# First graph layer: 512-column sums with the parts kept side by side, row statistics folded into the stored row, two steps moved to ScalarE, and another order of the end

## The chip, the cores and the metric

The kernel runs on one core of a Trainium2 chip. The metric is the device time of one execution in microseconds (us). Before the change it was executed three times: median 959.99 us, from 959.45 to 960.51. A profiled execution of the same kernel took 958.73 us, and its trace spans 956.9 us of these. The engines are PE (TensorE, matmuls), DVE (VectorE), ACT (ScalarE), POOL (GpSimd) and SP (SyncE, which here only issues DMAs).

## The reference, cut to what matters

`x` is 4096 x 256, `adj` is a 4096 x 4096 matrix of zeros and ones with a full diagonal.

```python
deg = max(row sums of adj, 1)
# layer 0
dinv = rsqrt(deg);  a_norm = dinv * (adj + I) * dinv      # dinv is a column: both factors scale the row
h0 = relu((a_norm @ x + x) @ W + b)
x1 = layernorm(x + h0)
# layer 1, on x1
attn_a, attn_b = sigmoid(concat(adj @ x1, x1) @ Wa.T + ba), the same with Wb, bb
h = x1 @ W_sa;  s_left = h @ a_l;  s_right = h @ a_r
e = adj * exp(-leaky_relu(s_left[:, None] + s_right[None, :], 0.01))
x_a = (e / (rowsum(e) + 1e-5)) @ h
x_b = adj @ (x1 @ W_gcnb) + b_gcnb
out = layernorm(x1 + sigmoid(attn_a * x_a + attn_b * x_b))
```

All of it is needed in nearly full fp32 precision. TensorE is fed fp32r operands, which hold only the high part of a value, so each value is kept as a high part and a low part, and products are summed over the parts.

## The kernel before, in words

**Opening (0 to 41 us).** `x` is transposed and multiplied by `W` (`turn_x`, `project`); the product z, as high and low part beside each other, stays in SBUF as `X[:, tile, 0:D | D:2D]`.

**First layer (41 to 314 us).** It runs over 32 tiles of 128 rows. Each engine has its own program, and the order on an engine is the order in which its code stands; semaphores join them. For tile m:

- SP loads four quarters of the tile's rows of `adj` (`raw`, 512 KB each), each into one buffer of its own.
- ACT turns them into bytes (`to_bytes`, L677, four times 1024 columns, with row sums for the degree), and copies the transposed words out of PSUM in two halves (`copy_words`, L683).
- PE transposes the packed words (`turn`, L1255, two halves of four), and sums the neighbours of the tile before (`sum_unit`, L1267): four units of 8 source tiles, each with two matmuls of 256 columns, one for the high and one for the low part, added in one PSUM area.
- DVE unpacks bytes into fp32r weights (`to_float`, L917, four times 1024 columns, one buffer for each unit). It then finishes the row: `combined` (L929, L933), `moments` (L939, L942), `normed` (L959 to L968: normalise, shift, high part, low part), and four row dots (`dot`, L948) with vectors `VB` for the scores and gates of the second layer.
- POOL computes degrees (L544 to L549), the reciprocal standard deviation (`norm_scale`, L554, L556), the tile's own term (`own_z`, L567 to L574) and column 128 of the stored row (`fix`, L581, L584). Every stored row is shifted by a fifteenth of its element 128, and that column carries ones in its place.

How the tiles stand to each other is set by the code order, for each engine's body of tile m:

| engine | order in the body of tile m |
|---|---|
| ACT | `to_bytes` 0, 1 of m; `copy_words` first half of m-1; `to_bytes` 2, 3 of m; `copy_words` second half of m-1 |
| PE | `turn` both halves of m; `sum_unit` 0 to 3 of m-1 |
| DVE | `combined` m-2; `to_float` 0 of m; `moments` m-2; `to_float` 1 of m; `normed` m-2; `to_float` 2 of m; two dots of m-2; `to_float` 3 of m |
| POOL | degrees m; `norm_scale` m-2; `own_z` m; `fix` m-2 |

`to_float` 0 and 1 of m wait for the first half of `copy_words` of m, 2 and 3 for the second. `to_float` u of m also waits until PE is through with unit u of m-1. The second `turn` of m waits for the second half of `copy_words` of m-1. `to_bytes` 0 of m waits for the degrees of m-2.

**Second layer (314 to 940 us).** Eight blocks of 512 rows, 32 steps each. A step has ten matmuls of 512 columns; ACT, DVE and POOL make its operands (`step`, `high`, `low`). The output rows of a block are finished during the next one (`weights`, `gated_sum`, `residual`, `normalise`).

**End (940 to 957 us).** The last block's rows are finished in four tiles (`part_A`, `part_E`, `logits4`, `gates4`, `sums4`, `scaled4`, `gated4`, `tanh4`, `residual4`, `normed4`). The bias row is added with a matmul of one row in plain fp32 (L1436).

Of the kernel before, what the change touches and what calls it, by code (L numbers as in the profile page):

```python
# [5 lines left out]
ALU = mybir.AluOpType  # L6
# [26 lines left out]
SHIFT = 1.0 / 15.0  # L33
FOLD = -1.0 / 240.0
TILE0 = 8
# [7 lines left out]
def two_layer_graph_kernel(nc, x, adj, W0, b0, Wsa, asa, Wg, bg, Wa, ba, Wb, bb, out):  # L43
# [17 lines left out]
    with ExitStack() as ctx:  # L61
# [29 lines left out]
        consts = keep("consts", [P, 5], F32)  # L91
# [4 lines left out]
        rstd = keep("rstd", [P, 2], F32)  # L96
        lg = keep("lg", [P, 2, 2], F32)
# [49 lines left out]
        ones4, _, at = sb("ones4", [P, P], F32, at=at)  # L147
        w4, _, at = sb("w4", [P, TPB, D], F32, at=a_X)
# [71 lines left out]
        s_af0 = sem("s_af0")  # L220
        s_mm = sem("s_mm")
# [28 lines left out]
        s_shift = sem("s_shift")  # L250
        s_foldc = sem("s_foldc")
# [84 lines left out]
        LATE_STEP = 13  # L336
        LATE_TILES = (NG - 2) * PACK
        SL_STEP = 11
# [11 lines left out]
        def _(sp):  # L350
# [114 lines left out]
            xs_in(3, 3)  # L465
            stream(NT + 4, 0)
            xs_in(4, 4)
# [42 lines left out]
            res_out(last - 1, TPB - 1)  # L510
            sp.wait_ge(s_step, NT * (NB - 1))
            for t in range(TPB):
                sp.dma_start(xe4[:, t, :], x1_dram[rows_of(last + t, t), :]).then_inc(s_xe4, 16)
            for t in range(TPB):
# [10 lines left out]
        def _(pool):  # L525
            pool.memset(ident[:, :], 0.0).then_inc(s_const, 1)
            pool.memset(ones[:, :], 1.0).then_inc(s_const, 1)
            for c, v in enumerate((-0.5, -1.0, EPS_NORM, 1.0, 0.0)):
                pool.memset(consts[:, c:c + 1], v).then_inc(s_const, 1)
            pool.wait_ge(s_const, 7)  # L530
# [44 lines left out]

            def fix(m, i):
# [10 lines left out]
            def tile(m, t):  # L587
                if there(m):
                    degrees(m, t)
                if there(m - 2):  # L590
                    norm_scale(t % 2, s_c0, TILE0 * (m - 2) + AGGR0, s_rstd0, m - 2)
# [25 lines left out]
            for k in range(NT):  # L617
                low(k, k)
                if k == 5:
                    norm_scale(1, s_c0, TILE0 * (NT - 1) + AGGR0, s_rstd0, NT - 1)  # L620
                if k == 9:
# [24 lines left out]
            pool.memset(ones4[:, :], 1.0).then_inc(s_one4, 1)  # L646
# [3 lines left out]
            for t in range(TPB):  # L650
                pool.wait_ge(s_xl4, 1 + t)
                pool.tensor_scalar(xe4[:, t, D:2 * D], xe4[:, t, D:2 * D], 0.5, None, ALU.add).then_inc(s_xl4, 1)
                pool.wait_ge(s_xl4, 2 + t)
                pool.tensor_tensor(xe4[:, t, 0:D], xe4[:, t, 0:D], xe4[:, t, D:2 * D], ALU.add).then_inc(s_x4, 1)
            for t in range(TPB):
                pool.wait_ge(s_mv4, t + 1)
                pool.tensor_tensor(vr4[:, t:t + 1], mv4[:, t, 1:2], consts[:, 2:3], ALU.add).then_inc(s_vr4, 1)
# [4 lines left out]
                if t < TPB - 1:  # L662
                    pool.wait_ge(s_nv4, t + 1)
                    pool.wait_ge(s_rs4, t + 1)
                    pool.tensor_tensor(nm4[:, t, 1:2], nm4[:, t, 0:1], rs4[:, t:t + 1], ALU.mult).then_inc(s_nm4, 1)

        @block.scalar
        def _(act):
# [22 lines left out]

            def z_high(q):
# [791 lines left out]
```

## Time and profile before

| | us |
|---|---|
| median of three runs | 959.99 |
| profiled execution, device time | 958.73 |
| its span in the trace | 956.9 |
| PE busy | 941.2 (98%) |
| DVE busy | 690.7 (72%) |
| ACT busy | 667.8 (70%) |
| POOL busy | 572.0 (60%) |

Busy time counts the instructions of an engine. Matmuls are pipelined and their ends are modelled, so a busy PE need not be at its peak: the distance from start to start says more. The share of the chain that ended last is the time in which an engine or line held up everything behind it. Start times below are us from the start of the span.

### The profile page before, as it was taken

The numbers are of one execution on the slowest core, as the hardware profiler recorded it, in microseconds if no ns is written. First come the engines' busy times: TensorE is split into PE (matmuls) and PEld (weight loads), VectorE is DVE, ScalarE is ACT, GpSimd is POOL, SyncE is SP. The second block draws the span as 40 slices with busy tenths as digits, with TensorE's granted clock in tenths as the row PEclk, the third lists the DMA queues.
The fourth block names the chain that finished last, engine by engine and source line by source line (L and its number), as shares of the span: only waits on it lengthen the run. The fifth ranks groups of instructions, "written<-read, shape, count | busy, mean of one in ns | idle before, by whom it ended". The sixth has DMA issues, their size and how long they took to land.

```text
span 956.9 us, 19742 instructions
## 1 busy us (share of the span) xinstructions
PE 941.2 (98%) x5530; PEld 835.6 (87%) x5530; DVE 690.7 (72%) x1387; ACT 667.8 (70%) x1233; POOL 572.0 (60%) x767
## 2 busy tenths in 40 slices
PE   7999999999999999999999999999999999999996
PEld 7999999999999788888888888888888888888885
DVE  4778888888888743587567657757757766875784
ACT  5876576665662787877877877777787787677773
POOL 0267667777766565565656565655555665565665
PEclk9999999999999999999999999999999999999999
DMA  9799999898885144443353333424333342434322
GB/s 315 206 326 363 367 324 296 286 301 289 291 289 166 55 171 171 176 167 135 135 208 135 116 142 114 148 104 129 128 133 130 104 164 99 154 104 148 121 93 72
DMA packets 54044, 176.42 MB, mean 184 GB/s; under 512 B 6354, under 2 KB 20466, under 8 KB 45170
## 3 DMA queue, kind: packets, MB, share of 16 engines
q1 hardware_dynamic: 54002, 175.94, 53.9%
q8 instruction: 16, 0.26, 0.1%
q14 instruction: 26, 0.21, 0.1%
HBM read 159.12 MB, written 16.79 MB: 184 GB/s over the span
## 4 chain that ended last, share of the span: by engine, by line
PE 97%; DVE 1%; DMA 1%; ACT 0%; issue 0%; SPq 0%; POOL 0%; POOLq 0%; DVEq 0%; ACTq 0%
PE bank L1267 25%; PE bank L1372 12%; PE bank L1373 12%; PE bank L1376 12%; PE bank L1357 12%; PE bank L1356 12%; PE bank L1390 4%; PE bank L1255 3%; PE bank L1307 3%; PE bank L1292 1%; DMA X_in<-in_x_dram 1%; PE bank L1429 0%; PE bank L1436 0%; DVE st L1214 0%; DVE r L1211 0%
## 5 line engine op out<-in xcount | busy, mean ns | idle before, releaser
L608 POOL TENSOR_TENSOR elo<-em,ehi 128x512 fp32r<-128x512 f32 x256 | 338.2, 1321 | 249.8 <-ACT ehi L774 249.8
L1030 DVE SCALAR_TENSOR_TENSOR em<-bank,qsr,af 128x512 f32<-128x512 f32 x256 | 191.2, 749 | 180.7 <-ACT bank L765 175.9
L1267 PE MATMUL bank<-X,af 128*128 128x256 f32 x2048 | 253.1, 284 | 0.0
L1267 PEld LDWEIGHTS bank<-X,af 128*128 128x128 f32 x2048 | 247.4, 192 | 0.0
L761 ACT ACTIVATE af<-adjw 128x512 fp32r (+1 forms) x256 | 161.3, 630 | 100.4 <-PE bank L1357 89.6
L1372 PE MATMUL bank<-ehi,xs 128*128 128x512 f32 x512 | 199.7, 390 | 1.1 <-ACT ehi L774 1.1
L1356 PE MATMUL bank<-af,xs 128*128 128x512 f32 x512 | 199.9, 390 | 0.0
L1357 PE MATMUL bank<-af,xs 128*128 128x512 f32 x512 | 199.7, 390 | 0.0
L1373 PE MATMUL bank<-ehi,xs 128*128 128x512 f32 x512 | 199.6, 390 | 0.0
L765 ACT ACTIVATE bank<-slB,nsr 128x512 f32 (+1 forms) x256 | 173.0, 676 | 5.8 <-DVE em L1030 5.8
L774 ACT CAST ehi<-em 128x512 fp32r<-128x512 f32 x256 | 155.2, 606 | 6.8 <-DVE em L1030 6.7
L1376 PE MATMUL bank<-elo,xs 128*128 128x512 f32 x512 | 157.9, 390 | 0.0
L677 ACT ACTIVATE rowb<-raw 128x1024 uint8<-128x1024 f32 x128 | 134.7, 1055 | 24.6 <-DMA raw<-in_adj_dram 16.6
L1372 PEld LDWEIGHTS bank<-ehi,xs 128*128 128x128 f32 x512 | 96.1, 188 | 22.0 <-ACT ehi L774 1.5
L1376 PEld LDWEIGHTS bank<-elo,xs 128*128 128x128 f32 x512 | 96.1, 188 | 20.4 <-POOL elo L608 0.4
L1373 PEld LDWEIGHTS bank<-ehi,xs 128*128 128x128 f32 x512 | 96.2, 188 | 20.3
L1356 PEld LDWEIGHTS bank<-af,xs 128*128 128x128 f32 x512 | 96.1, 188 | 19.9 <-DVE otA_lo L1040 1.1
L1357 PEld LDWEIGHTS bank<-af,xs 128*128 128x128 f32 x512 | 96.2, 188 | 18.4
L917 DVE TENSOR_SCALAR af<-adjw 128x1024 fp32r (+1 forms) x128 | 89.1, 696 | 23.1 <-PE bank L1267 18.9
L683 ACT COPY adjw<-bank 128x512 f32<-128x512 f32 (+1 forms) x64 | 37.0, 580 | 70.8 <-PE bank L1255 70.8
L948 DVE SCALAR_TENSOR_TENSOR bank<-u,VB 128x256 f32<-128x256 f32 x128 | 54.5, 445 | 0.0
L556 POOL TENSOR_TENSOR rstd<-vare,consts 128x1 f32<-128x1 f32 x60 | 44.3, 738 | 4.7
(143 smaller groups left out, 1057.2 us busy)
## 6 DMA issues: line engine op xcount, KB each, us to landing
raw<-in_adj_dram SPq DMA_DIRECT2D x128, 512.0 KB, 5.5
xs<-x_parts SPq DMA_DIRECT2D x64, 1024.0 KB, 4.9
x_parts<-x1p SPq DMA_DIRECT2D x32, 256.0 KB, 5.6
xe<-x_parts SPq DMA_DIRECT2D x32, 256.0 KB, 3.8
X_in<-in_x_dram SPq DMA_DIRECT2D x8, 512.0 KB, 9.3
xres<-in_x_dram SPq DMA_DIRECT2D x32, 128.0 KB, 5.5
adj_spill<-adjw SPq DMA_DIRECT2D x2, 2048.0 KB, 10.8
adjw<-adj_spill SPq DMA_DIRECT2D x2, 2048.0 KB, 9.5
```

The source lines that it names most:

```text
L608: pool.tensor_tensor(elo[:, k % EH_SLOTS, :], em[:, k % EM_SLOTS, :], ehi[:, k % EH_SLOTS, :].bitcast(F32), ALU.subtract).then_inc(s_elo, 1)
L677: act.activation(rowb[:, t % 2, q * QUARTER:(q + 1) * QUARTER], raw[:, q, :], ACT.Copy, bias=ZERO, accum_out=degq[:, t % 2, q:q + 1]).then ...
L761: act.activation(af[:, k % AF_SLOTS, :], chunk, ACT.Copy, bias=-ZERO).then_inc(s_af, 1)
L765: act.activation(e1x[0 if first else k % 2][:, :], sl, ACT.Exp, bias=nsr[:, T * PACK + b:T * PACK + b + 1], scale=SLOPE - 1.0).then_inc(s_ ...
L774: act.copy(ehi[:, (k - 1) % EH_SLOTS, :], em[:, (k - 1) % EM_SLOTS, :]).then_inc(s_ehi, 1)
L1030: dve.scalar_tensor_tensor(out=em[:, k % EM_SLOTS, :], in0=e1x[0 if first else k % 2][:, :], scalar=qsr[:, col:col + 1], in1=af[:, k % AF_ ...
L1267: ins = pe.matmul(bank[i][:, 0:D], af0[:, unit, j * P:(j + 1) * P], X[:, unit * JU + j, part * D:(part + 1) * D], start=(unit == 0 and j = ...
L1356: pe.matmul(accA[c][:, :], hi[c], a, start=(k == 0), stop=False, skip_group_check=True)
L1357: ins = pe.matmul(accA[c][:, :], lo[c], a, start=False, stop=(k == NT - 1), skip_group_check=True)
L1372: pe.matmul(accE[c][:, :], hi[c], eh, start=(k == 0), stop=False, skip_group_check=True)
L1373: pe.matmul(accE[c][:, :], lo[c], eh, start=False, stop=False, skip_group_check=True)
L1376: ins = pe.matmul(accE[c][:, :], hi[c], el, start=False, stop=(k == NT - 1), skip_group_check=True)
```

## The change

First layer:

- `sum_unit` does one matmul of 512 columns (high and low part beside each other) where there were two of 256. The two halves of the PSUM bank are added by DVE: `combined` gets one operation more.
- The last of the four `to_float` of a tile goes from DVE to ACT (`last_unit`). It stands at the head of ACT's body, two tiles late.
- The shift is folded into the normalisation: POOL's `norm_shift` computes it from the moments with two more operations on 128x1, and DVE's `row` writes the shifted row in one operation. The copy of the row into its high part goes to ACT (`row_high`), three tiles late, between the third and the fourth `to_bytes`. The low part stays on DVE (`row_low`), after `to_float` 2.
- So that dots of the shifted row give the dots of the row, the four vectors in `VB` are adjusted once ahead of tile 1 (four row sums on ACT, `fold_vectors` on DVE).

End and joins:

- The bias is added as an fp32r matmul of two rows (high and low part), prepared by POOL; the four logits and gates go in pairs; the residual is made ready by POOL (doubled input plus one) and added by POOL for three of four tiles; `part_A(3)` goes ahead of `part_E(2)`; `xe4` is loaded ahead of one output DMA.
- At the start of the second layer the last two rows' dots and parts, and the tables, go some steps later; `tile_out` of the last tile follows one more `xs` load.

```diff
 def sum_unit(m, i, unit):
-    pe.wait_ge(s_af0, UNITS * m + unit + 1)
+    if unit < UNITS - 1:
+        pe.wait_ge(s_af0, (UNITS - 1) * m + unit + 1)
+    else:
+        pe.wait_ge(s_af3, m + 1)
...
-        for part in range(2):
-            ins = pe.matmul(bank[i][:, 0:D], af0[:, unit, j * P:(j + 1) * P],
-                            X[:, unit * JU + j, part * D:(part + 1) * D], ...
+        ins = pe.matmul(bank[i][:, :], af0[:, unit, j * P:(j + 1) * P], X[:, unit * JU + j, :], ...
 # POOL
+def norm_shift(m, i):
+    pool.wait_ge(s_c0, TILE0 * m + AGGR0)
+    pool.tensor_scalar(shift[:, i:i + 1], mv[:, i, 0:1], MEAN, u[:, ONES:ONES + 1], ALU.mult, ALU.add)\
+        .then_inc(s_shift, 1)
+    norm_scale(i, s_c0, TILE0 * m + AGGR0, s_rstd0, m)
+    pool.wait_ge(s_shift, 2 * m + 1)
+    pool.wait_ge(s_rstd0, 2 * m + 2)
+    pool.tensor_scalar(shift[:, i:i + 1], shift[:, i:i + 1], rstd[:, i:i + 1], SHIFT, ALU.mult, ALU.mult)\
+        .then_inc(s_shift, 1)
 # ACT
+def row_high(m, i):
+    act.wait_ge(s_c0, TILE0 * m + 4)                      # row of m is written
+    after(act, s_x1out[i], 8 * (m - i))
+    act.copy(x1p[:, i, 0:D], u[:, :]).then_inc(s_x1h, 1)
+def last_unit(m, slot, t):
+    act.wait_ge(s_word, 2 * m + 2)
+    after(act, s_mm, UNITS * m)
+    act.activation(af0[:, 3, :] ..., adjw[...].bitcast(U8) ..., ACT.Copy, bias=-ZERO).then_inc(s_af3, 1)
-def tile(m, t, prev):
+def tile(m, t, prev, before):
+    if there(m - 2):
+        last_unit(m - 2, before, (t - 2) % TPB)
     to_bytes(m, t, 0)
     to_bytes(m, t, 1)
     copy_words(m - 1, prev, (t - 1) % TPB, 0)
     to_bytes(m, t, 2)
+    if there(m - 3):
+        row_high(m - 3, (t - 3) % 2)
     to_bytes(m, t, 3)
     copy_words(m - 1, prev, (t - 1) % TPB, 1)
 # DVE
+def row(m, t):
+    dve.wait_ge(s_shift, 2 * m + 2)
+    dve.tensor_scalar(u, u, rstd[:, i:i + 1], shift[:, i:i + 1], ALU.mult, ALU.add).then_inc(s_c0, 1)
 def normed(m, t):
-    ... normalise, shift, high part, dot 0, low part, dot 1
+    row(m, t); dot(m, t, 0); dot(m, t, 1)
+def row_low(m, t):
+    dve.wait_ge(s_x1h, m + 1)
+    dve.tensor_tensor(x1p[:, i, D:2 * D], u, x1p[:, i, 0:D], ALU.subtract).then_inc(s_x1, 1)
 def tile(m, slot, t):
     ...
     to_float(m, slot, t, 2)
+    row_low(m - 2, e)
     dot(m - 2, e, 2)
     dot(m - 2, e, 3)
-    to_float(m, slot, t, 3)
```

## Rows read from the trace of the kernel before

**Rows 1.** The page, costliest groups: the matmuls of the first layer's sums.
```profile
L1267 PE MATMUL bank<-X,af 128*128 128x256 f32 x2048 | 253.1, 284 | 0.0
```
**Rows 2.** Timeline of PE (start, us, engine, line, operation): first layer, then two steps' starts.
```profile
152.41 1.03 PE L1255 MATMUL bank<-ident,rowb 128*128 128x128 f32 x8
153.20 7.91 PE L1267 MATMUL bank<-X,af 128*128 128x256 f32 x64
...
298.59 15.60 PE L1267 MATMUL bank<-X,af 128*128 128x256 f32 x128
...
935.09 0.39 PE L1356 MATMUL bank<-af,xs 128*128 128x512 f32 x1
...
937.35 0.39 PE L1356 MATMUL bank<-af,xs 128*128 128x512 f32 x1
```
**Rows 3.** Timeline of ACT over one tile of the first layer.
```profile
153.04 0.59 ACT L683 COPY adjw<-bank 128x512 f32<-128x512 f32 x1 [2.70 <-PE bank L1255]
153.53 1.06 ACT L677 ACTIVATE rowb<-raw 128x1024 uint8<-128x1024 f32 x1
...
154.58 1.05 ACT L677 ACTIVATE rowb<-raw 128x1024 uint8<-128x1024 f32 x1
...
155.62 0.57 ACT L683 COPY adjw<-bank 128x512 f32<-128x512 f32 x1
...
161.59 0.59 ACT L683 COPY adjw<-bank 128x512 f32<-128x512 f32 x1 [2.69 <-PE bank L1255]
```
**Rows 4.** Timeline of DVE and POOL in the same tile: unpacking, moments, scale, normalised row.
```profile
153.58 0.41 POOL L544 TENSOR_TENSOR degs<-degq 128x2 f32<-128x2 f32 x1
...
154.81 0.22 POOL L547 TENSOR_SCALAR degs<-degs 128x1 f32<-128x1 f32 x1 [0.20 <-POOL degs L545]
...
155.50 0.69 DVE L917 TENSOR_SCALAR af<-adjw 128x1024 fp32r x1
...
156.11 0.42 DVE L939 BATCH_NORM_STATS2 stats<-u 128x6 f32<-128x256 f32 x1
...
156.31 0.19 POOL L549 TENSOR_TENSOR rdeg<-rdeg,consts 128x1 f32<-128x1 f32 x1
...
156.69 0.18 DVE L942 BATCH_NORM_AGGREGATE mv<-stats 128x2 f32<-128x6 f32 x1 [0.16 <-DVE stats L939]
...
156.95 0.19 POOL L554 TENSOR_TENSOR vare<-mv,consts 128x1 f32<-128x1 f32 x1 [0.45 <-DVE mv L942]
157.22 0.93 POOL L556 TENSOR_TENSOR rstd<-vare,consts 128x1 f32<-128x1 f32 x1
157.42 0.69 DVE L917 TENSOR_SCALAR af<-adjw 128x1024 fp32r x1 [0.55 <-PE bank L1267]
...
158.19 0.67 DVE L959 TENSOR_SCALAR u<-u,mv,rstd 128x256 f32<-128x256 f32 x1
```
**Rows 5.** Timeline at the last tile's predecessor, where POOL and DVE do not overlap.
```profile
310.76 0.55 POOL L556 TENSOR_TENSOR rstd<-vare,consts 128x1 f32<-128x1 f32 x1
...
311.35 0.41 DVE L959 TENSOR_SCALAR u<-u,mv,rstd 128x256 f32<-128x256 f32 x1 [0.93 <-POOL rstd L556]
```
**Rows 6.** Groups by line in the second layer: an ACT operation on 256 columns.
```profile
L821 ACT ACTIVATE w<-w 128x256 f32<-128x256 f32 x1 | 0.4, 420 | 1.7 <-DVE w L1082 1.7
```
**Rows 7.** Timeline of ACT: first half of words of tile 2.
```profile
51.15 0.56 ACT L683 COPY adjw<-bank 128x512 f32<-128x512 f32 x1
```
**Rows 8.** Busy time, granted clock (the 1.00) and DMA where the second layer starts.
```profile
314.00:318.00 4.00, 2.89 (x12) 1.54 (x11) 2.75 (x7) 3.05 (x6) 1.38 (x2) 1.00 0.01 2
```
**Rows 9.** Timeline of the end: a bias matmul, the last product, DVE's last operation.
```profile
941.00 0.69 PE L1436 MATMUL bank<-bgB,ones 1*128 1x256 f32 x2
941.63 0.39 PE L1429 MATMUL bank<-Wg_sb_hi,otA_hi 128*128 128x258 f32 x1
...
949.10 0.28 PE L1429 MATMUL bank<-Wsa_sb_hi,otE_lo 128*128 128x258 f32 x1
...
954.18 0.41 DVE L1240 TENSOR_SCALAR w<-r,mv,rs 128x256 f32<-128x256 f32 x1 [0.93 <-POOL rs L661]
```

More of the change, by code:

```diff
@@ L721, in _ @@
                     copy_words(0, slot_of(0), 0, q - 11)
+            act.wait_ge(s_prep, 9)
+            act.wait_ge(s_vb, 16 * 5)
+            for v in range(4):
+                after(act, s_vsum, v - 1)
+                act.activation(junk[:, v % 2, :], VB[:, v, :], ACT.Copy, accum_out=vfold[:, 0, v:v + 1])\
+                    .then_inc(s_vsum, 1)
             for s in range(SPILL + 1):
-                if s == SPILL:
-                    act.wait_ge(s_prep, 9)
                 for t in range(2 if s == 0 else 0, TPB):
-                    tile(s * TPB + t, t, slot_of(s - 1 if t == 0 else s))
+                    tile(s * TPB + t, t, slot_of(s - 1 if t == 0 else s), slot_of(s - 1 if t < 2 else s))
             def sl_copy(half, n, turned_sl):
@@ L745, in _ @@
             chunk_tiles(NB - 1)
-            tile(NT, 0, SLOTS - 1)
+            tile(NT, 0, SLOTS - 1, SLOTS - 1)
+            last_unit(NT - 1, SLOTS - 1, TPB - 1)
+            row_high(NT - 2, 0)
             def tables(first, last):
@@ new lines, in normed, with fold_vectors @@
+            def normed(m, t):
+                row(m, t)
+                dot(m, t, 0)
+                dot(m, t, 1)
+            def row_low(m, t):
+                i = t % 2
+                dve.wait_ge(s_x1h, m + 1)
+                dve.tensor_tensor(x1p[:, i, D:2 * D], u[:, :], x1p[:, i, 0:D].bitcast(F32), ALU.subtract)\
+                    .then_inc(s_x1, 1)
+            def fold_vectors():
+                dve.wait_ge(s_vsum, 4)
+                dve.scalar_tensor_tensor(out=vfold[:, 1, :], in0=VB[:, :, ONES], scalar=MEAN, in1=vfold[:, 0, :],
+                                         op0=ALU.mult, op1=ALU.add).then_inc(s_vfold, 1)
+                dve.wait_ge(s_vfold, 1)
+                dve.tensor_scalar(vfold[:, 0, :], vfold[:, 1, :], FOLD, None, ALU.mult).then_inc(s_vfold, 1)
+                dve.wait_ge(s_vfold, 2)
+                for v in range(4):
+                    dve.tensor_scalar(VB[:, v, :], VB[:, v, :], vfold[:, 0, v:v + 1], None, ALU.add)\
+                        .then_inc(s_vfold, 1)
+                dve.wait_ge(s_vfold, 6)
+                dve.memset(VB[:, :, ONES], 0.0).then_inc(s_vfold, 1)
+                dve.wait_ge(s_vfold, 7)
@@ L1120, in _ @@
             moments(NT - 2, a)
-            normed(NT - 2, a)
+            row(NT - 2, a)
+            dve.wait_ge(s_tabe, len(EARLY))
+            step(0, 0, True)
+            dot(NT - 2, a, 0)
+            dot(NT - 2, a, 1)
+            row_low(NT - 2, a)
+            step(1, 1, True)
             dot(NT - 2, a, 2)
             dot(NT - 2, a, 3)
-            dve.wait_ge(s_tabe, len(EARLY))
-            step(0, 0, True)
-            step(1, 1, True)
             combined(NT - 1, b)
@@ L1220, in _ @@
             gates4(0)
-            gates4(1)
             sums4(0)
@@ L1435, in part_A @@
                 product3(qA_last[t], otA_hi, otA_lo, Wg_hi, Wg_lo, t, True)
-                pe.matmul(qA_last[t][:, 0:D], ones4[0:1, :], bgB[0:1, :], start=False, stop=True,
+                pe.matmul(qA_last[t][:, 0:D], onesr[0:2, :], bias[0:2, :], start=False, stop=True,
                           skip_group_check=True).then_inc(s_qA4, 1)
```

178 lines of the change are left out of this document (106 added, 72 removed).

## The prediction

> **What bounds the kernel now.** I read the page first: its costliest groups show that the sums of the first layer never wait, 0.0 us idle ahead of 2048 matmuls [rows 1]. Then the timeline of PE [rows 2]: 8 transposes start at 152.41 and the matmuls at 153.20, so the transposes take 0.79 us. From 153.20 to 298.59 lie 17 tiles, so a tile takes 8.55 us and its 64 matmuls 7.76 us, which is 0.121 us for each 256 columns. PE sets the first layer's end, 298.59 + 2 x 7.76 = 314.1 (the last row covers two tiles without transposes between). In the second layer ten matmuls of 512 columns take 937.35 - 935.09 = 2.26 us, which is 0.226 us each.
>
> Then the timelines of the other engines over one tile, for the order in which they pass work on. ACT has room: it waits 2.7 us for PE's transposes in each tile [rows 3]. The reader is to see there where that wait stands, in front of the first half of `copy_words`, because the change puts another wait close behind it.
>
> **The sums.** 32 matmuls of 0.226 take 7.23 us, against 7.76. PE's own tile falls to 7.23 + 0.79 = 8.02 us. Over 32 tiles that would be 17 us, if PE stayed the bound. It does not, by what follows.
>
> **The new loop.** In ACT's body of tile m+1, `copy_words` first half of m is followed by one `to_bytes`, and then by `row_high` of m-2, which waits for DVE's `row` of m-2. DVE writes that row in its body of tile m, behind `to_float` 0 of m and the moments of m-2, and `to_float` 0 of m waits for that very `copy_words`. So each tile holds a closed loop through ACT, DVE and POOL that can't overlap itself. Behind the waiting `row_high` on ACT stand `to_bytes` 3, the second half of `copy_words` (for which the second `turn` of the next tile on PE waits), `last_unit`, `to_bytes` 0 and 1, and then the next first half of `copy_words`. Before, the row hung on nothing that ACT waited for.
>
> Its length, link by link:
> - `copy_words`, to its end: 0.59 [rows 3]; on to DVE 0.04, as from POOL's end at 311.31 to DVE's start at 311.35 [rows 5].
> - `to_float` 0 to the start of the moments: 156.11 - 155.50 = 0.61; from there to POOL's first operation, 156.95 - 156.11 = 0.84 [rows 4].
> - POOL's scale up to DVE's row: 158.19 - 156.95 = 1.24; two more operations on 128x1 at 0.22 each, one of them behind a wait of 0.20 [rows 4]: 0.64 more, less 0.04 for the first, which nothing keeps waiting. Together 1.84.
> - `row`, taken as the normalisation of before: 0.67 [rows 4], and 0.04 on to ACT.
> - `row_high` on 256 columns: 0.42 by the nearest row [rows 6], less 0.1, since ACT starts an operation about 0.1 ahead of the end of the one before (153.04 + 0.59 against 153.53 [rows 3]): 0.33.
> - `to_bytes` 3: 154.58 - 153.53 = 1.05. `copy_words` second half: 0.49. `last_unit` has 1024 columns as `to_bytes` has, 1.06 less 0.1, about 0.97. `to_bytes` 0 and 1: 2.10 [rows 3].
>
> The sum is 0.63 + 1.45 + 1.84 + 0.71 + 0.33 + 1.05 + 0.49 + 0.97 + 2.10 = 9.57 us. The pow on POOL took 0.93 where DVE's `to_float` 1 ran beside it, and 0.55 where nothing did [rows 4, 5]. Before, that `to_float` waited 0.55 us for PE and met the pow; in a loop of this length PE is well ahead, so it starts straight behind the moments and meets POOL's first operation. That costs again at least the 0.38 already in the sum and at most its whole 0.69, so 0 to 0.3 more. I take 0.13 and a loop of 9.7 us. The low bound has no meeting at all: pow 0.55 and row 0.41 [rows 5], 9.57 - 0.38 - 0.26 = 8.93. The high bound is 9.57 + 0.3, and 0.4 for the loop over POOL below: 10.3. All of it lies above the 8.55 of before.
>
> The Trainium skill bears on this place: its page "SBUF — State Buffer", section "Who interferes with whom", says that VectorE in a two-port mode and GpSimd share one pair of ports, that the one that starts first holds it for its whole instruction, and that the other blocks fully. The trace agrees (0.93 against 0.55). By that rule POOL's first operation waits out all of `to_float` 1, the loop is 9.87 us instead of 9.7, and the total some 5 us higher than mine.
>
> **When the loop starts and ends.** It runs from the first half of `copy_words` of tile 2, which started at 51.15 [rows 7]. The change puts four row sums of 256 columns (4 x 0.42) and two `last_unit` (2 x 0.97) in front of it on ACT, 3.6 us; some of it goes into waits for `raw`, so I take 1.9, with bounds 0 and 3.6. `fold_vectors` on DVE runs in that shadow. So the first is at 53.0, and that of tile 30 at 53.0 + 28 x 9.7 = 324.6. To the end of its second half are 6.7 us (0.63 + 1.45 + 1.84 + 0.13 + 0.71 + 0.33 + 1.05 + 0.57), then the second `turn`, 0.4, then PE sums tiles 30 and 31, 2 x 7.23: 346.2 us. Against 314.1 that is 32.1 us later. PE then idles about 1.7 us in every tile.
>
> **DVE, DMA and POOL.** DVE gives up one `to_float` (0.69) and the copy of the high part, and takes one more operation on PSUM; it is not the bound either way, so this is 0. The DMAs of a tile are the same and get more time: 0. POOL has a loop of its own: from `row` over `row_high`, `to_bytes` 3, `copy_words`, `to_float` 2, `row_low`, `fix`, the degrees of the next tile, and its scale. That is 0.71 + 0.33 + 1.05 + 0.57 + 0.04, 0.65 and 0.45 for the two on DVE (estimates from 0.69 and 0.42 [rows 4, 6]), 0.7 for `fix` (two operations and a wait), 2.9 for the degrees (153.58 to 156.50) and 1.84 + 0.13 [rows 4]: 9.4 us. It is hidden while it is shorter than the other.
>
> **The second layer's start.** PE idled 1.11 us there [rows 8]; ACT and DVE now come ahead of PE, which may give that back, and `combined` of the last tile has an operation more in front of PE's use of its bank (about 0.5), with two dots of about 0.4 ahead of it. I take 0, bounds -1 and +1. The later steps for tables and `row_high` are hidden behind 0.226 us matmuls in a stretch where PE is full: 0.
>
> **The end.** The bias matmul took 941.63 - 941.00 = 0.63 [rows 9]; in fp32r with 256 columns I put it at 0.11, half of 0.226. Four of them stand in the chain up to the last product at 949.10: 2.1 us. Behind it, 5.5 us of work on DVE, ACT and POOL lead to 954.59 [rows 9]; the pairs shorten them, and POOL, which now adds the residual and prepares the bias, may lengthen them. I take -2, bounds -3.5 and +1.
>
> **The sum** against the profiled execution: 958.7 + 32.1 - 2 = 988.8. The median of the runs was 1.3 above that execution, so **990 us**.
>
> **Rivals.**
> - **PE stays the bound.** If `row` of m-2 were written before ACT comes to `row_high`, ACT would not wait, and its work of 4 x 1.05 + 2 x 0.49 + 0.97 + 0.33 = 6.5 us would fit into a tile. The tile is 8.02 us, the first layer 17 us shorter, the total 960 - 17 - 2 = 941. It decides from a loop under 8.02 us. ACT's and DVE's idle time speak for it; the code order and a low bound of 8.93 speak against it. It is right only if I misread who waits for whom.
> - **The loop is close to 8.55** and nothing can be measured: it would need every link shorter than any row. 957 to 962.
> - **POOL's loop is the longer one.** With a pow of the degrees that meets DVE as well it goes beyond 10.3 us: 28 x 0.6 = 17 us above mine, 1007 or more.
> - **The clock.** PE idles in each tile, which it never did. Where it idled 1.11 of 4 us the granted clock was 1.00, that is 2.4 GHz [rows 8]. If it fell to 1.2 GHz, a tile would take twice 8.02 us on PE; a tenth of the layer in that state is 3 tiles, 3 x (16.0 - 9.7) = 19 us more, about 1009. The Trainium skill, page "TensorE: Matmul & The Clock Gate", section "A second HAM failure mode: psum-queue depth-cycling", tells of a kernel in which short idle stretches between groups of matmuls made the clock swing; by that rule the time is this case's 1009 or more, and the row above does not bear it out so far.
>
> **Chances.** The loop with 8.93 to 10.3 us, 970 to 1006 with the other bounds: 0.80. POOL's loop or the clock, above 1006: 0.06. No change: 0.03. PE the bound: 0.11. So slower 0.86, same 0.03, faster 0.11; a difference under 0.2% can't be told from none. The range 970 to 1006 leaves out 0.2.
>
> **What would show it.** In the profile after, the PE timeline shows 32 matmuls in about 7.2 us and then idle time before the second `turn`, released by ACT's `copy_words`; the distance from tile to tile is 9.7 us; ACT has a wait of about 3.2 us ahead of `row_high` (4.76 up to the end of the row, less 0.49 and 1.06), ended by DVE's row, and its wait for PE's transposes is gone; the second layer starts at 346; the granted clock stays at 1.00; the span behind the last step is 2 us shorter. Wrong is the prediction if PE is still without idle time in the first layer, or if ACT's wait ahead of `row_high` is short.

## The result and the profile after

The kernel after takes 1028.34 us (median of four runs, 1027.45 to 1028.91) against 959.94 us for the kernel before in the same session. The ratio is 1.0712, with a 95% interval from 1.0693 to 1.0730. The prediction was 990 us with a range of 970 to 1006. The direction was right, and the loop that it named is in the trace. The size was wrong: the change costs 68 us, not 30, because each turn of the loop takes 10.73 us where 9.7 was forecast and 10.3 was its upper bound, and because the start of the second layer, put at 0, costs 8.4 us.

The span of the profiled execution grew from 956.9 to 1026.0 us, by 69.1. The page of the kernel after, the costliest groups of the first layer:

```profile
span 1026.0 us, 17856 instructions
PE 947.7 (92%) x4502; PEld 790.2 (77%) x4502; DVE 675.5 (66%) x1323; ACT 709.4 (69%) x1303; POOL 579.2 (56%) x839
...
L1365 PE MATMUL bank<-X,af 128*128 128x512 f32 x1024 | 251.7, 405 | 0.0
...
L741 ACT CAST x1p<-u 128x256 fp32r<-128x256 f32 x32 | 13.0, 405 | 125.3 <-DVE u L1036 125.3
```

The last line is `row_high`: 13 us of work, and 125.3 us in which ACT stood in front of it for DVE's row. Before, no engine waited so long for one thing in this layer; the most was ACT's 70.8 us for PE. The waits of the kernel after from 50 to 376 us (what waits, for whom, us in total, times, longest):

```profile
ACT x1p L741 <- DVE u L1036: 119.3, 30, 6.8
...
PE bank L1351 <- ACT adjw L728: 57.4, 29, 4.0
...
POOL row_sb L590 <- DVE mv L1020: 45.8, 31, 3.5
DVE af L992 <- ACT adjw L728: 45.3, 53, 2.0
DVE u L1036 <- POOL row_sb L596: 42.5, 30, 1.5
```

PE, which never waited here before [rows 1], now waits for ACT's `copy_words` in every tile. Read as a ring it is the forecast loop: PE and DVE wait for ACT, ACT for DVE, DVE for POOL, POOL for DVE. PE's timeline shows the period; the second `turn` starts at 296.32, 307.08 and 317.89:

```profile
296.32 0.63 PE L1351 MATMUL bank<-ident,rowb 128*128 128x128 f32 x4 [2.53 <-ACT adjw L728]
296.70 7.52 PE L1365 MATMUL bank<-X,af 128*128 128x512 f32 x32
304.06 0.60 PE L1351 MATMUL bank<-ident,rowb 128*128 128x128 f32 x4
307.08 0.63 PE L1351 MATMUL bank<-ident,rowb 128*128 128x128 f32 x4 [2.42 <-ACT adjw L728]
...
317.89 0.63 PE L1351 MATMUL bank<-ident,rowb 128*128 128x128 f32 x4 [2.45 <-ACT adjw L728]
318.27 9.13 PE L1365 MATMUL bank<-X,af 128*128 128x512 f32 x32
...
328.65 0.63 PE L1351 MATMUL bank<-ident,rowb 128*128 128x128 f32 x4 [0.81 <-ACT adjw L728]
...
361.01 0.63 PE L1351 MATMUL bank<-ident,rowb 128*128 128x128 f32 x4 [2.27 <-ACT adjw L728]
361.40 14.77 PE L1365 MATMUL bank<-X,af 128*128 128x512 f32 x64
```

From `copy_words` of tile 2 to that of tile 30 (53.03 to 353.44 on ACT) a tile takes 10.73 us on average, where 8.55 stood before [rows 2]. The periods of PE's second `turn` are 10.26 to 10.28 at first, one is 12.3 (to the start at 103.37), and from 156 us on they are between 10.6 and 11.1. The tile of 12.3 us is one in which ACT started its `to_bytes` 1.47 us late.

Where the 69.1 us went, by three marks:
- The layer's last sums end at 361.40 + 14.77 = 376.2, against 298.59 + 15.60 = 314.2 [rows 2]: +62.0.
- From there to the start of the end (the first cast of the last block's sums, 1008.46 against 938.06) it took 632.3 against 623.9: +8.4.
- From that cast to the span's end 17.54 against 18.84: -1.3.

The second part is lost in its first ten microseconds. PE after its last sums:

```profile
378.74 0.47 PE L1452 MATMUL bank<-af,xs 128*128 128x512 f32 x1 [2.58 <-ACT af L836]
...
381.44 0.79 PE L1468 MATMUL bank<-ehi,xs 128*128 128x512 f32 x1 [1.53 <-ACT ehi L849]
...
384.86 0.80 PE L1468 MATMUL bank<-ehi,xs 128*128 128x512 f32 x1 [2.19 <-DVE u L1007]
...
386.73 0.63 PE L1452 MATMUL bank<-af,xs 128*128 128x512 f32 x1
387.15 0.63 PE L1453 MATMUL bank<-af,xs 128*128 128x512 f32 x1
```

The three waits are 6.3 us together, where the kernel before idled 1.11. Behind them the matmuls start 0.43 us apart instead of 0.23, up to 390.85. The busy times of that stretch (start:end, length, PE, PEld, DVE, ACT, POOL, granted clock, DMA share, GB/s) give the reason, a mean granted clock of 0.68. It was 1.00 from 376 to 379 us and 0.50, that is 1.2 GHz, from 381.4 to 390.0, after PE had fallen idle.

```profile
376.00:392.00 16.00, 9.69 (x26) 6.86 (x26) 9.52 (x21) 10.33 (x21) 7.79 (x9) 0.68 0.00 0
```

### The profile page after: what moved, and what is told of

Its sections match the earlier page's. It is cut to its first block, busy times and chain, and to the rows that moved or that the text cites. A ratio compares the mean times of both kernels' runs of the same rounds, so it can differ in the third digit from the quotient of the medians.

```text
span 1026.0 us, 17856 instructions
## 1 busy us (share of the span) xinstructions
PE 947.7 (92%) x4502; PEld 790.2 (77%) x4502; DVE 675.5 (66%) x1323; ACT 709.4 (69%) x1303; POOL 579.2 (56%) x839
## 4 chain that ended last, share of the span: by engine, by line
PE 61%; DVE 1%; POOL 0%; ACT 0%; issue 0%; POOLq 0%; DVEq 0%; ACTq 0%
PE bank L1468 11%; PE bank L1469 11%; PE bank L1472 11%; PE bank L1453 11%; PE bank L1452 11%; PE bank L1486 4%; PE bank L1525 1%; DVE bank L1026 0%; PE bank L1502 0%; DVE otA_lo L1134 0%; PE bank L1532 0%; DVE em L1124 0%; POOL rs L698 0%; POOL r L690 0%; ACT otA_hi L884 0%
## 5 line engine op out<-in xcount | busy, mean ns | idle before, releaser
L1365 PE MATMUL bank<-X,af 128*128 128x512 f32 x1024 | 251.7, 405 | 0.0
L1365 PEld LDWEIGHTS bank<-X,af 128*128 128x128 f32 x1024 | 197.8, 196 | 41.4
L992 DVE TENSOR_SCALAR af<-adjw 128x1024 fp32r (+1 forms) x96 | 67.8, 707 | 54.0 <-ACT adjw L728 45.3
L741 ACT CAST x1p<-u 128x256 fp32r<-128x256 f32 x32 | 13.0, 405 | 125.3 <-DVE u L1036 125.3
L1351 PE MATMUL bank<-ident,rowb 128*128 128x128 f32 x256 | 39.6, 279 | 57.4 <-ACT adjw L728 57.4
L1351 PEld LDWEIGHTS bank<-ident,rowb 128*128 128x128 f32 x256 | 29.5, 141 | 67.4 <-ACT rowb L722 63.4
```

Of the source, the lines that this page charges most:

```text
L1365: ins = pe.matmul(bank[i][:, :], af0[:, unit, j * P:(j + 1) * P], X[:, unit * JU + j, :], start=(unit == 0 and j == 0), stop=(unit == UNIT ...
```

## The experiments

The theory of the prediction is that the loop through ACT, closed by `row_high`'s wait, is all that holds the layer up, and that without it PE is the bound again. One rival is a second limit behind it, in DVE's own body with its wait for POOL; others are ACT's amount of work and TensorE's clock. The medians of all runs stand in the table; "tile" is the usual distance between tiles in the later part of the layer, behind 165 us.

| run | median us | ratio to before (95%) | tile us |
|---|---|---|---|
| after | 1028.34 | 1.0693 to 1.0730 | 10.8 |
| high part on DVE | 999.72 | 1.0401 to 1.0436 | 9.8 |
| no wait for the row | 989.97 | 1.0291 to 1.0326 | 9.5 |
| moments first | 1012.10 | 1.0527 to 1.0562 | 10.4 |
| before, 512-column sums only | 980.57 | 1.0199 to 1.0233 | 9.3 |
| high part a tile later | 991.54 | 1.0325 to 1.0360 | 9.5 |
| the same, moments first | 993.86 | 1.0344 to 1.0379 | 9.7 |
| later start of the high part at the join | 1025.62 | 1.0679 to 1.0715 | 10.8 |
| own term behind the row | 1012.74 | 1.0544 to 1.0580 | 10.2 |
| high part later, short scale | 964.78 | 1.0040 to 1.0073 | 8.6 |
| 512 sums, last unit on ACT | 968.54 | 1.0077 to 1.0110 | 8.9 |
| the same, high part on ACT | 965.02 | 1.0049 to 1.0083 | 8.6 |
| short scale, own term beside PSUM work | 953.30 | 0.9910 to 0.9956 | 8.15 |
| the same, and the join | 950.85 | 0.9881 to 0.9925 | 8.15 |

### Is it the loop through ACT?

**High part on DVE.** From the kernel after, `row_high` goes from ACT and DVE makes the high part itself.

```diff
-                if there(m - 3):
-                    row_high(m - 3, (t - 3) % 2)
...
 def row_low(m, t):
...
+                dve.tensor_copy(x1p[:, i, 0:D], u[:, :]).then_inc(s_x1h, 1)
```

> The changed kernel with the high part of the row copied by DVE again, just ahead of row_low, and no row_high on ACT. Loop theory: what holds the first layer is that ACT waits for DVE's row between two copies of words on which that row itself hangs. Without it PE is the bound again: a tile takes 8.0 to 8.3 us (10.3 to 10.8 now), no wait of PE for copy_words, total 945 to 955. Rival, work: ACT has too much with last_unit and its own waits; then a tile stays near 10 us or over, total over 1000. Rival, clock: TensorE at the lower clock in part of the tiles sets the pace; then a tile stays over 9 us.

**No wait for the row.** `row_high` stays where it is, with its duration, and copies the bias row instead of the tile's row, so that there is nothing to wait for; the stored high part comes from other data.

```diff
-                act.wait_ge(s_c0, TILE0 * m + 4)
...
-                act.copy(x1p[:, i, 0:D], u[:, :]).then_inc(s_x1h, 1)
+                act.copy(x1p[:, i, 0:D], b0B[:, :]).then_inc(s_x1h, 1)
```

> The changed kernel with row_high left on ACT with its place and size, but copying the bias row b0B, which is ready, instead of the row: the stored high part is wrong data, and ACT no longer waits for the row. Loop theory: as in e1, a tile takes 8.0 to 8.3 us and the total is 943 to 955, since the 0.4 us of the copy fit into ACT's idle time. Rival, work: a tile stays at 10 us or more, since ACT's work is the same to the instruction.

Both expectations missed, 999.72 and 989.97. In the second the wait on ACT is gone and the span falls from 1026.0 to 988.2: the loop through ACT holds 37.8 of the 69.1 us, and 31.3 stay without it. By the same three marks these are +26.0 in the layer, whose last sums end at 340.2, +6.6 behind it and -1.3 at the end. In the first, DVE has the copy to do as well, and a tile takes 9.8 us instead of 9.5. ACT's amount of work is not the cause, since the second kernel has it all, and neither is the clock: from 110 to 300 us the granted clock is 1.00 in both. Two waits of the kernel without a wait for the row, from 50 to 330 us, show who took its place:

```profile
DVE u L1035 <- POOL row_sb L596: 44.3, 29, 1.5
...
PE bank L1364 <- DVE af L991: 26.4, 25, 1.6
```

PE waits for `to_float` 2 on DVE, and DVE stood 1.5 us in every tile in front of its row for POOL. That is the second limit, and with it the step "it is not the bound either way, so this is 0" of the prediction falls.

**High part a tile later.** The same question with the real data: ACT makes the high part behind the `last_unit` of the next body, when the row is long written.

```diff
                     last_unit(m - 2, before, (t - 2) % TPB)
+                if there(m - 4):
+                    row_high(m - 4, t % 2)
...
-                if there(m - 3):
-                    row_high(m - 3, (t - 3) % 2)
...
+            row_high(NT - 3, 1)
             row_high(NT - 2, 0)
```

> The changed kernel with row_high on ACT one body later, right behind last_unit (row_high of m-4 in the body of m), so that the next copy of words no longer hangs on it. Revised theory, two loops: with ACT's loop gone, DVE's own row of work with its wait for POOL is the bound, as in e2: from row to row 9.4 to 9.7 us (dots, to_float 2, row_low, dots, three operations of combined, to_float 0, moments, to_float 1, 1.5 us of waiting for POOL's scale, row 0.93). Total 985 to 995. First theory (one loop, then PE): 8.0 to 8.3 a tile, 945 to 955.

991.54 us, inside what was expected, and within 2 us of the kernel without the wait.

### What makes DVE's body so long?

**512-column sums only.** The kernel before, with nothing changed but the sums and the operation more in `combined`.

```diff
-                    for part in range(2):
-                        ins = pe.matmul(bank[i][:, 0:D], af0[...], X[:, unit * JU + j, part * D:(part + 1) * D],
+                    ins = pe.matmul(bank[i][:, :], af0[...], X[:, unit * JU + j, :],
...
+                dve.scalar_tensor_tensor(out=ui, in0=sums[:, 0:D], scalar=rdeg[:, t, 0:1], in1=ui, ...)
```

> The kernel before with one part of the change alone: sums as 32 matmuls of 512 columns, and one more operation in combined. If 512-column matmuls cost 0.226 to 0.23 us and DVE (7.5 us busy of 8.55, 8.0 with the added operation) keeps up, a tile takes 8.0 to 8.1 us and the total is 943 to 947. If DVE becomes the bound, a tile takes 8.2 to 8.5 us and the total is 948 to 960.

It missed both ranges, the upper one by more than 20 us: 980.57, slower than before. Its first tiles are PE's 8.15 us apart, and from about the seventh on PE stops in the middle of the sums. Its PE timeline (the starts of `turn`, and one tile in full):

```profile
83.09 1.03 PE L1258 MATMUL bank<-ident,rowb 128*128 128x128 f32 x8
...
91.24 1.03 PE L1258 MATMUL bank<-ident,rowb 128*128 128x128 f32 x8
...
108.88 1.03 PE L1258 MATMUL bank<-ident,rowb 128*128 128x128 f32 x8
109.67 3.88 PE L1269 MATMUL bank<-X,af 128*128 128x512 f32 x16
114.19 3.94 PE L1269 MATMUL bank<-X,af 128*128 128x512 f32 x16 [0.64 <-DVE af L917]
117.98 1.03 PE L1258 MATMUL bank<-ident,rowb 128*128 128x128 f32 x8
```

DVE had been ahead of PE and used its lead up. The reader can see this coming in the kernel before, in the busy times of the layer's middle (same columns as above):

```profile
110.00:300.00 190.00, 190.00 (x1604) 189.98 (x1603) 168.15 (x447) 116.69 (x221) 137.34 (x268) 1.00 0.88 293
```

168.15 of 190 is 7.57 us of DVE work in a tile of 8.55. With the added operation of 0.48 it is 8.05 already, and in the run with 512-column sums about 1.1 us of idle time that nothing covers comes on top: 0.7 for POOL's scale and 0.16 for the moments among them. In the kernel before, DVE did not wait for POOL in this stretch; its `to_float` 1 waited about 0.5 us for PE instead. So DVE's body is about 9.15 us, above the 8.02 that PE was to reach and above the 8.55 of before; the tiles are 9.1 us early in the layer and 9.3 later.

**Moments first**, once from the kernel after and once from the kernel with the high part a tile later: the moments go ahead of `to_float` 0, so that both `to_float` lie beside POOL's scale.

```diff
-                to_float(m, slot, t, 0)
                 if there(m - 2):
                     moments(m - 2, e)
+                to_float(m, slot, t, 0)
```

> The changed kernel with the moments of row m-2 ahead of to_float 0 of m on DVE: only the order is other. Loop theory: the moments no longer hang on the first copy of words, but the loop closes through DVE over the second one: to_float 2 (0.61), row_low, two dots and three operations of combined (2.9 in all), moments to POOL 0.98, POOL 2.06, row 1.06, row_high 0.31, to_bytes 1.05, copy_words 0.56 and 0.25 on to DVE: some 9.7 us a tile, 1.0 us less than in the looped part now, total 990 to 1010. Rival, work: nothing changes, 1028.

> e5 with the moments ahead of to_float 0 on DVE, so that two unpackings (0.61 + 0.69) lie between the moments and the wait for POOL instead of one. Two-loop theory: the wait of 1.5 us falls to about 0.7, a tile takes 8.6 to 8.9 us, the total is 962 to 972. If it is DVE's amount of work and not its wait that bounds, nothing changes against e5.

1012.10 and 993.86 us: the first missed 990 to 1010 by 2 us, the second missed 962 to 972 and is 2.3 us slower than without the edit. In the first the span fell by 13.8, 0.5 us in a tile, where 1.0 was expected; the ring was counted with POOL's scale at 2.06 us, and it takes 2.69 (248.77 to 251.46). In the second nothing was gained, although one more `to_float` lies between the moments and the wait. That is what its rival, DVE's amount of work, had forecast, but the trace shows why the wait did not shrink. DVE and POOL there:

```profile
167.45 1.29 DVE L993 TENSOR_SCALAR af<-adjw 128x1024 fp32r x2 [0.15 <-issue]
167.52 1.28 POOL L590 TENSOR_SCALAR row_sb<-mv,u 128x1 f32<-128x1 f32 x1 [0.33 <-DVE mv L1021]
...
169.89 0.27 POOL L596 TENSOR_SCALAR row_sb<-row_sb,rstd 128x1 f32<-128x1 f32 x1 [0.20 <-issue]
170.19 0.93 DVE L1037 TENSOR_SCALAR u<-u,rstd,row_sb 128x256 f32<-128x256 f32 x1 [1.44 <-POOL row_sb L596]
```

POOL's operation on 128x1, the same kind as the 0.27 below it, takes 1.28 us, exactly while the two `to_float` run, and 1.21 to 1.29 in the first kernel too. The wait for POOL is 1.44, against 1.52 without the edit. The Trainium skill, "SBUF — State Buffer", section "Who interferes with whom", says that VectorE in a two-port mode and GpSimd lock each other out for whole instructions; by that rule, the trace agrees (1.28 against 0.27). So these unpackings cannot hide POOL's latency here.

**Own term behind the row.** POOL's own term of the next tile waits until DVE has written the row. It costs POOL a wait.

```diff
                 if there(m - 2):
                     norm_shift(m - 2, t % 2)
+                    pool.wait_ge(s_c0, TILE0 * (m - 2) + 4)
                 if there(m):
                     own_z(m, t)
```

> The changed kernel with one wait more on POOL: its own term for tile m starts behind DVE's row of m-2, not beside it. If the row takes 0.93 us because POOL's addition starts 0.04 us after it on the same port, it takes 0.41 now, the loop is 0.5 us shorter (10.2 to 10.3 a tile in the looped part) and the total is 1012 to 1016. If the row's time is its own (two scalars by pointer), or POOL's lateness closes another loop, the total is 1028 or more.

1012.74 us, inside the expected range. The row of the kernel after and of this kernel, each with POOL's operation that started beside or behind it:

```profile
303.95 0.93 DVE L1036 TENSOR_SCALAR u<-u,rstd,row_sb 128x256 f32<-128x256 f32 x1 [1.53 <-POOL row_sb L596]
303.99 0.73 POOL L577 TENSOR_TENSOR pre<-X 128x256 f32 x1
```

```profile
303.06 0.41 DVE L1037 TENSOR_SCALAR u<-u,rstd,row_sb 128x256 f32<-128x256 f32 x1 [1.53 <-POOL row_sb L596]
...
303.88 0.76 POOL L577 TENSOR_TENSOR pre<-X 128x256 f32 x1 [0.85 <-DVE u L1037]
...
303.98 0.95 DVE L1027 SCALAR_TENSOR_TENSOR bank<-u,VB 128x256 f32<-128x256 f32 x1
```

The row falls from 0.93 to 0.41, the value of [rows 5], and 28 x 0.52 = 14.6 us account for most of the 15.7 that the span lost. The collision itself is not gone; it now hits the second dot, which takes 0.95 and lies outside the loop through ACT.

### Two other ways to split the work, from the kernel before

**512 sums, last unit on ACT.** The kernel with 512-column sums, with the fourth unpacking on ACT behind the first `copy_words`.

```diff
                 copy_words(m - 1, prev, (t - 1) % TPB, 0)
+                last_unit(m - 2, before, (t - 2) % TPB)
...
-                to_float(m, slot, t, 3)
```

> e4 (the kernel before with 512-column sums) with the fourth unpacking on ACT, behind the first copy of words of the tile after. In e4 a tile took 9.15 us, held by DVE. Theory (DVE's serial row of work): 0.61 to 0.69 us less, 8.4 to 8.6 us a tile, total 955 to 965. If PE is the bound then: 8.15 a tile, 947 to 950. If ACT's extra work closes a loop: 965 or more.

**The same, high part on ACT**, one body later and with the shift as its bias; the low part stands behind the dots on DVE.

```diff
+                if there(m - 4):
+                    row_high(m - 4, t % 2)
...
-                dve.tensor_scalar(x1p[:, i, 0:D], ui, shift[:, i:i + 1], None, ALU.add).then_inc(s_c0, 1)
```

> e10 with the high part of the row on ACT as well, but one body later (row m-4 in the body of m, between the second to_bytes and the first copy of words), with the shift as its bias, and the low part on DVE behind the dots. DVE has 0.46 us less; no copy of words hangs on a row that hangs on it. Theory: PE is the bound again at 8.15 us a tile (32 x 0.23 + 0.79), 12 us less than before in 31 tiles, total 946 to 952. If DVE still bounds: 8.3 to 8.5 a tile, 953 to 960. If the place of the copy on ACT closes a loop: over 960.

968.54 missed 955 to 965, and 965.02 missed 946 to 952. They take 0.37 and 0.25 us from the tile (9.26, 8.89 and 8.64 on average), where they take an unpacking of 0.69 us and a high part of 0.35 or more from DVE. I had again counted work and not how much longer the rest gets when it meets POOL: in the second, a `to_float` 2 of 1.22 us instead of 0.69 stood beside POOL's own term. Why the first gave only 0.37 of its 0.69 us was not looked into further; its `to_float` 2 is 0.68.

### Taking the second limit away

**High part later, short scale.** From the kernel with the high part a tile later. POOL computes only the variance and its pow; DVE makes the summand from the mean during the pow, and the row becomes (u + summand) times the reciprocal deviation.

```diff
-                pool.tensor_scalar(shift, mv, MEAN, u[:, ONES], ALU.mult, ALU.add)
                 norm_scale(i, s_c0, TILE0 * m + AGGR0, s_rstd0, m)
-                pool.tensor_scalar(shift, shift, rstd, SHIFT, ALU.mult, ALU.mult)
...
+                dve.scalar_tensor_tensor(out=shift, in0=mv, scalar=MEAN, in1=u[:, ONES], ALU.mult, ALU.add)
+                dve.tensor_scalar(shift, shift, SHIFT, None, ALU.mult)
-                dve.tensor_scalar(u, u, rstd, shift, ALU.mult, ALU.add)
+                dve.tensor_scalar(u, u, shift, rstd, ALU.add, ALU.mult)
```

> e5 (row_high one body later) with POOL's scale short again: POOL does its two operations of before, DVE makes the summand in two operations on 128x1 while it waits, and the row is (u + summand) * scale. Two-loop theory: DVE's wait for POOL falls from 1.5 to 0.2 to 0.9 us, two small operations (0.5 with their waits) are added, so a tile takes 8.8 to 9.4 instead of 9.6 us and the total is 970 to 985, still slower than before since the row, a dot and to_float 2 keep meeting POOL's own term on the port. If the amount of DVE work alone bounds, it is no faster than e5 (991).

964.78 us, better than the forecast range. DVE's wait for POOL fell from 1.5 to 0.53 us, and the tile by 0.9. What was left were the two collisions with POOL's own term, here in this kernel:

```profile
168.45 0.75 DVE L1039 TENSOR_SCALAR u<-u,row_sb,rstd 128x256 f32<-128x256 f32 x1 [0.53 <-POOL rstd L566]
...
170.26 1.22 DVE L985 TENSOR_SCALAR af<-adjw 128x1024 fp32r x1
```

**Own term beside PSUM work.** POOL's body gets another order, so that the own term stands beside `combined`, which reads PSUM.

```diff
+                if there(m - 3):
+                    norm_shift(m - 3, (t - 3) % 2)
                 (degrees of m)
-                if there(m - 2):
-                    norm_shift(m - 2, t % 2)
-                if there(m):
-                    own_z(m, t)
-                if there(m - 2):
-                    fix(m - 2, t % 2)
+                if there(m - 3):
+                    fix(m - 3, (t - 3) % 2)
+                if there(m - 1):
+                    own_z(m - 1, (t - 1) % TPB)
```

> e9 with POOL's own term moved: in POOL's body the order is scale of m-3, degrees of m, fix of m-3, own term of m-1, so that its three operations on 256 columns (2.5 us) run beside DVE's combined and moments, which read PSUM or one operand, and not beside the row, a dot and to_float 2. Theory (the port shared with POOL is the rest of DVE's lateness): in e9 the row took 0.75, the second dot 0.61 and to_float 2 1.22, where 0.41, 0.46 and 0.69 are their times alone; with some 1.0 us less than 8.55 DVE no longer bounds, PE does at 8.15 a tile, and the total is 948 to 957. If the amount of DVE's work bounds, or the collision only moves to to_float 0 and the scale, a tile stays at 8.5 and the total at 962 to 968.

953.30 us, inside the expected range, and faster than before by 0.4 to 0.9%. PE is the bound again; its `turn` starts 8.15 us apart. DVE and POOL in one tile of it:

```profile
169.74 0.48 DVE L999 SCALAR_TENSOR_TENSOR u<-bank,rdeg,pre 128x256 f32<-128x256 f32 x1
170.08 0.74 POOL L577 TENSOR_TENSOR pre<-X 128x256 f32 x1 [0.19 <-issue]
170.26 0.48 DVE L1002 SCALAR_TENSOR_TENSOR u<-bank,rdeg,u 128x256 f32<-128x256 f32 x1
...
171.23 0.91 DVE L987 TENSOR_SCALAR af<-adjw 128x1024 fp32r x1
171.68 1.05 POOL L584 TENSOR_TENSOR pre<-pre,b0B 128x256 f32<-128x256 f32 x1
...
174.34 0.41 DVE L1041 TENSOR_SCALAR u<-u,row_sb,rstd 128x256 f32<-128x256 f32 x1 [0.52 <-POOL rstd L566]
```

The two operations of `combined` keep their 0.48 beside POOL's 0.74; one operand of each is in PSUM and one in SBUF. The row is at 0.41. `to_float` 2 is at 0.69, where it was 1.22. One collision is left, the `to_float` of 0.91 with the last operation of the own term. The edit also puts POOL's scale ahead of the degrees, but DVE's wait for it stayed at 0.52, so the gain is that of the shorter operations.

### The join

**Later start of the high part at the join**, from the kernel after, and the same edit on the last kernel: `row_high` of tile 30 goes behind the first step of the second layer.

```diff
-            row_high(NT - 2, 0)
...
                 step(k, ...)
+                if k == 0:
+                    row_high(NT - 2, 0)
```

> The changed kernel with the high part of the last row but one (row 30) copied by ACT behind the first step of the second layer instead of ahead of it. PE's wait of 2.6 us for ACT's first operand there should go, and with less idle time the stretch at the lower clock behind it (ten matmuls in 4.1 us instead of 2.3) shortens: total 3 to 7 us less, 1021 to 1025. If DVE's lateness alone sets that start, 0 to 2 us.

> e12 with the high part of row 30 copied by ACT behind the first step of the second layer. In e9 PE idled 2.5, 0.7 and 2.2 us there and ran its next ten matmuls at half the clock. If DVE and ACT are in time in the first layer, this start costs no more than before (1.1 us of idle time) and the total is 942 to 950; if the start stays late for DVE's sake, 950 to 956.

1025.62 us in the first case, 2.7 less than the kernel after and 0.6 above what was expected. PE's wait for ACT's weights is gone, but the two others grew, from 1.53 to 2.48 us for ACT's `ehi` and from 2.19 to 2.54 us for DVE, and the lower clock behind them stayed. 950.85 us in the second, 2.5 less than without it and 0.85 above the expected range. It is the fastest kernel of this study, 0.75 to 1.2% faster than before. Its first layer ends 9 us earlier than before, its join still costs 3.6 us more, and the end gives about 1.

## Why the prediction was right or wrong

- **"The sums", nearly right.** 32 matmuls were put at 0.226 us each, 7.23; they take 7.36 (296.70 to 304.06), 0.230 each. PE's own tile is 8.15, not 8.02. It doesn't matter in a loop that others set; it is 4 us for the rival in which PE is the bound.
- **"The new loop", right in mechanism.** Its waits are in the trace: PE idle ahead of the second `turn`, released by `copy_words`, and ACT's wait ahead of `row_high` ended by DVE's row, 3.90 us where about 3.2 was forecast.
- **"When the loop starts", right.** The first `copy_words` of tile 2 starts at 53.03; 53.0 was forecast. The 1.9 us in it were taken near the middle of bounds from 0 to 3.6, so the close fit is partly luck. What is seen is that the waits for `raw`, 1.15 and 0.37 us on ACT in the kernel before, are gone there.
- **"Its length, link by link" is the step that failed, by its size**: 9.7 forecast with 10.3 as the upper bound, 10.26 in the first tiles, 10.73 on average. This timeline of the kernel after, ACT, DVE and POOL over one tile, has the links:

```profile
299.50 0.56 ACT L728 COPY adjw<-bank 128x512 f32 x1
...
300.31 0.69 DVE L992 TENSOR_SCALAR af<-adjw 128x1024 fp32r x1 [0.48 <-ACT adjw L728]
...
300.91 0.42 DVE L1017 BATCH_NORM_STATS2 stats<-u 128x6 f32<-128x256 f32 x1
...
301.72 0.69 DVE L992 TENSOR_SCALAR af<-adjw 128x1024 fp32r x1
301.89 0.65 POOL L590 TENSOR_SCALAR row_sb<-mv,u 128x1 f32<-128x1 f32 x1 [0.85 <-DVE mv L1020]
...
305.01 0.41 ACT L741 CAST x1p<-u 128x256 fp32r<-128x256 f32 x1 [3.90 <-DVE u L1036]
...
306.37 0.56 ACT L728 COPY adjw<-bank 128x512 f32 x1
...
307.21 1.06 ACT L754 ACTIVATE af<-adjw 128x1024 fp32r x1 [0.27 <-ACT adjw L728]
...
310.26 0.56 ACT L728 COPY adjw<-bank 128x512 f32 x1
```

| link | forecast | first tile (53.03) | this tile (299.50) |
|---|---|---|---|
| `copy_words` to `to_float` 0 | 0.63 | 0.60 | 0.81 |
| to the moments | 0.61 | 0.61 | 0.60 |
| to POOL's first operation | 0.84 | 0.97 | 0.98 |
| POOL's scale | 1.84 | 1.92 | 2.06 |
| row, and on to ACT | 0.71 | 1.05 | 1.06 |
| `row_high` | 0.33 | 0.31 | 0.31 |
| `to_bytes` 3 | 1.05 | 1.05 | 1.05 |
| `copy_words` to `last_unit` | 0.49 | 0.70 | 0.84 |
| `last_unit`, `to_bytes` 0 and 1 | 3.07 | 3.05 | 3.05 |
| sum | 9.57 (+0.13) | 10.26 | 10.76 |

  Two links make most of the 0.56 to the first tile, the row (0.34) and `last_unit` (0.21). The row was taken at 0.67, between 0.41 and a full collision; in every tile it meets POOL's own term and takes 0.92 us or more, and the hand-over to ACT takes 0.12, not 0.04. The step looked at the operation that DVE's `to_float` meets and not at the one that the row meets, though POOL's own term stands right behind the scale and starts with the row. With the own term behind the row it takes 0.41. `last_unit` waits for the copy that ACT issued just before it, 0.27 us here; I took the two as back to back, although `last_unit` waits on a semaphore which that copy sets. POOL's first operation meets `to_float` 1, as forecast, at 0.65 instead of 0.27, and the scale is near its 1.84 + 0.13.

  The last column is longer in the hand-offs between engines (0.81, 2.06, 0.84). The rows of DVE and POOL lose their shapes from 159.78 us on, a mark of the part of the code that runs as a loop with computed addresses, and that is where the period goes from 10.3 to 10.6 and more: 18 tiles from 155.92 to 350.40 take 10.80 on average. That the addresses cause it was not tested. 28 x (10.73 - 9.7) = 28.8 us, and about 1 us behind the last tile, make the 30 us between 346.2 and 376.2.
- **"DVE, DMA and POOL ... this is 0" failed as reasoning**, though not in the sum: the longer loop hid it. DVE's body with its wait for POOL is 9.5 us, so the loop, once cured, leaves a kernel 3% slower than before, as the runs without the wait measured.
- **The rival "PE stays the bound" (941 us, chance 0.11) failed for the same reason**: with the wait gone, the total is 989.97. It was priced as if ACT's wait were the only obstacle.
- **The rival "POOL's loop is the longer one" did not come true**, though the total lies in its range. POOL waited for DVE's moments in each tile, 45.8 us in 31 waits and 0.85 us in the tile above, so its loop was not the bound: 10.76 - 0.85 = 9.9 us, where 9.4 was forecast.
- **"The second layer's start ... 0, bounds -1 and +1" failed.** It costs 8.4 us: 5.2 us more idle time on PE, and the rest in matmuls at the lower clock (ten took 386.73 to 390.85, 4.1 us instead of 2.3). The step named the work on ACT and DVE at the join, and then called them ahead of PE. In a loop that holds all engines together nobody is ahead: the rows of tiles 30 and 31 were still to be finished when PE came. It is not only `row_high`: the kernel before with 512-column sums only, which has none on ACT, takes 629.6 us for this part, 5.8 more than before.
- **"The end ... -2" nearly right**: -1.3. The fp32r bias matmul takes 0.31 us up to the next product, not 0.11: the estimate of half a 512-column matmul was too low. The last product comes 1.2 us earlier.
- **The rival "the clock" happened in part and cost little in the layer.** The prediction wanted 1.00 throughout; the mean granted clock from 110 to 300 us is 0.96, and 7 of the 28 tiles from 60.25 to 350.40 have 0.84 or 0.85, the others 1.00. A tile at the lower clock for a part of its sums took 9.13 us for them instead of 7.52, and yet the next `turn` came 10.76 us behind the last one, as without it: PE's 2.4 us of idle time took it up, the 0.81 in the row at 328.65 is what is left of it. In four of the seven the slack did not suffice: DVE's `to_float` 0, on which the loop hangs, then waited for PE to be through with its buffer,

```profile
213.54 0.70 DVE L992 TENSOR_SCALAR af<-adjw 128x1024 fp32r x1 [0.69 <-PE bank L1365]
```

  and the tiles took 10.99, 11.07, 11.12 and 11.06 us, 0.3 to 0.7 more than their neighbours, some 2 us together. The forecast added the whole time; in a loop that PE does not set, most of PE's own slowness comes out of its slack. Where PE was the bound, at the join, the same drop cost its full price.

## What to carry to other kernels

When an in-order engine gets a wait on something that its own earlier output led to, write down the whole ring and add up its links; the sum is the least period, whatever the busy shares say. Then remove that ring on paper and do the same for the next engine: its busy time per tile, plus each wait inside its body that no other work covers, is the next limit, and a gain on the bounding engine is only worth the distance down to it. Unpackings on VectorE did not cover GpSimd's latency here, they stretched it; the vector operations that read PSUM were the ones to lay beside GpSimd's wide ones, and of the ways tried the chain between the two was cut best by giving the waiting engine the small operations.

## What the runs showed of the hardware

- Operations that met on POOL and DVE took longer, on either side: the row of 0.41 took 0.93 or 0.75, `to_float` of 0.69 took 0.91 to 1.22, a dot of 0.47 took 0.95, and a POOL operation on 128x1 of 0.27 took 0.65 to 1.28. The two operations of `combined`, which read PSUM, stayed at 0.48 beside POOL.
- In the kernel before the granted clock is 1.00 from 40 to 938 us, also at the join, where PE idled 1.11 us. In the kernel after it fell in 7 of 28 tiles, with 2.0 us of idle time in front of the second `turn` on average (57.4 in 29), and behind 6.3 us of idle time in ten at the join. In the kernel with the own term behind the row, where that idle time is 1.7 us (49.7 in 29), the mean granted clock of the whole execution is 0.989 against 0.981 for the kernel after. The Trainium skill, "TensorE: Matmul & The Clock Gate", section "A second HAM failure mode: psum-queue depth-cycling", tells of such swings between groups of matmuls; this trace agrees in that the sums of some tiles took 9.1 us instead of 7.5, at a mean granted clock of 0.84 in those tiles.
- A 512-column fp32r matmul of the sums takes 0.230 us, where two of 256 took 0.242: the wide form saves 5%, not more.
